# Attention by token tile: squares, sums and strips of the first half moved, products of the groups in another order

## The chip, the cores and the metric

One Trainium2 chip. The kernel runs on 8 cores, each on its own sequence of 256 tokens, with no exchange between them. The metric is the device time in microseconds of the slowest core.

## What is computed

The reference applies four blocks with residuals to x (8 sequences, 256 tokens, 128 features): a Mamba-like block, a mixture of 8 experts and a shared one, latent attention, and the same mixture again. The change lies in attention alone, which is, cut to what matters:

```python
xh = x.reshape(b, t, H, HD).transpose(0, 2, 1, 3)      # H = 16 heads of HD = 8
q_c = xh through W_DQ, W_UQ;  q_c_norm = _rms_norm(q_c, q_norm_w)
q = jnp.concatenate([q_c_norm, q_c_norm @ W_QR.T], axis=-1)
k_c, v_c = xh through W_DKV, W_UKV;  k_c_norm = _rms_norm(k_c, k_norm_w)
k = jnp.concatenate([k_c_norm, xh @ W_KR.T], axis=-1)
scores = jnp.einsum('bhqd,bhkd->bhqk', q, k) * scale
attn = softmax(scores + causal)
ctx = jnp.einsum('bhqk,bhkd->bhqd', attn, v_c);  out = ctx @ W_O.T
```

The x that goes in is layer-normalised first, and out is added to it.

## The kernel before, in words

Each core has C = 2 token tiles of 128 rows. The 16 heads form NG = 4 groups of HG = 4 heads. TensorE runs an order written out by hand (`attn_pe`), and so do ScalarE (`attn_act`), VectorE (`attn_dve`) and GpSimd; they meet through semaphores alone. PS are the eight PSUM banks.

First half of attention (groups 0 and 1) and second half (groups 2 and 3), called b = 0 and 1 in the code:
- `attn_pe` transposes each token tile (L986) and multiplies it with `w_all`, which gives for every group queries, keys and values in one product (L989). Eleven filler products `keep_clock(11, 5)` (L720) follow; they compute nothing that is used.
- ScalarE squares queries and keys (L606, `squares`), VectorE sums by head (L1439, `mean_squares`), ScalarE takes logarithm and root (L614, L618), VectorE forms normalised keys and queries (L1448, L1449, `keys`) and adds the second term of the keys (L1455, `rotated`).
- Every key and query is kept as a sum of a rounded high part (ScalarE, L623, L627) and a low part (VectorE L1461 for the first half's keys, GpSimd L437, L442 for the rest). TensorE transposes these pads (L996). ScalarE also writes values (L633).
- Each head of a group has 32 lanes. So that one product serves four heads, the transposed keys are laid out as strips `k_z`: one strip for each head, zero elsewhere. ScalarE (L640, L686), VectorE (L1468) and GpSimd (L449) write them. ScalarE first copies groups 2 and 3 (L680) and the lower half of group 1 (L677) out of PSUM for GpSimd, which can't read it there.

Then for each group g, on TensorE: masks and scores for the maxima (L1007 and L1037 for the first token tile, narrow; L1020 and L1046 for the second, wide); VectorE takes the maxima (L1482, L1485) and writes them in two parts into the query pad (L1490, L1493); TensorE transposes queries with maxima (L996) and ScalarE copies them out (L649); scores less maxima, wide (L1071) and narrow (L1081); ScalarE's exponentials (L697, L702); GpSimd clears the future in `probs` (L456, `hide_future`, for groups 0 to 2; group 3 is masked on TensorE, L1075, L1084); products with values (L1100, `values`), copied out by ScalarE or VectorE (L654, L1520); transposes back (L1155 for groups 0 and 1, L1166 for groups 2 and 3), division by the sums and addition to X (L1503, L1507, L1514). Two more runs of filler products (L720) surround the transposes for the next block.

The semaphores that decide are set in lines such as these:

```python
pe.wait_ge(s_kt, 1)       # second_mask(1): groups 2 and 3 copied out of bank 5
pe.wait_ge(s_ot, g)       # values(g), 0 < g < 3: the one bank of outputs is free
```

Of the kernel before, what the change touches and what calls it, by code (L numbers as in the profile page):

```python
# [30 lines left out]
def hybrid_kernel(nc, x, front_w, gate_in_w, mamba_w, moe_w, latent_w, low_w, w_o_t, out):  # L31
# [22 lines left out]
    with ExitStack() as ctx:  # L54
# [195 lines left out]
        def o_bank(g):  # L250
            return 7 if g < NG - 1 else 3
# [34 lines left out]
        def projected(bank, n):  # L286
            return PS[:, bank:bank + n, :].rearrange("p i (c n) -> p (i c) n", c=C)[:, :, 0:(NSEC + 1) * HG * HD]
# [4 lines left out]


# [53 lines left out]
        def _(pool):  # L347
# [103 lines left out]
            def hide_future(g):  # L451

                pairs = [[0, HG], [1, P]]
                for c, at_ in enumerate((0, T)):
                    pool.wait_ge(s_exp, 2 * g + c + 1)
                    pool.affine_select(out=probs[:, g % 3, :, at_:at_ + P], in_=probs[:, g % 3, :, at_:at_ + P],  # L456
# [29 lines left out]
        def _(act):  # L486
# [104 lines left out]
            def attn_act():  # L591
# [11 lines left out]

                def squares(b):
                    act.wait_ge(s_qkvm_ps, b + 1)
# [3 lines left out]
                def log(b):  # L609
                    act.wait_ge(s_ss, b + 1)  # L610
                    act.wait_ge(s_rms_eps, 1)
                    for c in range(C):
                        own = part(ss, b)[:, c:TILES // 2:C, :, :]
# [15 lines left out]
                def value_columns(b):  # L629

                    act.wait_ge(s_k2, C * (b + 1))
                    for c in range(C):
                        act.activation(part(v_pad, b)[:, c:TILES // 2:C, :, 0:HD], section(b, 2)[:, c:TILES // 2:C],  # L633
# [22 lines left out]
                squares(0)  # L656
                rows_back()
# [4 lines left out]
                squares(1)  # L662
                act.wait_ge(s_pads, 5)
                key_high(0)
                query_high(0)
                log(1)
                value_columns(0)
                root(1)
# [45 lines left out]
        def _(pe):  # L714
# [262 lines left out]
            def attn_pe():  # L977
# [4 lines left out]
                for half in range(2):  # L982
                    for c in range(C):
# [3 lines left out]
                        for i in (2 * half, 2 * half + 1):  # L987
                            o = PS[:, i, c * 2 * P:c * 2 * P + (NSEC + 1) * HG * HD].rearrange("p (s n) -> p s n", s=NSEC + 1)
                            mm = pe.matmul(o, acc[:, rows(c)], w_all[:, :, HG * i:HG * (i + 1), :].rearrange("p s j e -> p s (j e)"),  # L989
                                           start=True, stop=True)  # L990
                    mm.then_inc(s_qkvm_ps, 1)
                keep_clock(11, 5)

                def turn_pad(pad, bank, at_, g):
                    for c in range(C):
                        mm = pe.transpose(PS[:, bank, at_ + c * P:at_ + (c + 1) * P],  # L996
                                          pad[:, C * g + c, :, :].rearrange("p j s -> p (j s)"), eye)
# [60 lines left out]
                def scores(g):  # L1058
# [18 lines left out]
                    mm.then_inc(s_e_ps, 1)  # L1077
                    if 0 < g < NG - 1:
                        pe.wait_ge(s_exp, 2 * g)
# [496 lines left out]
```

## Time and profile before

| | |
|---|---|
| median of 3 runs | 114.86 us (114.67 to 115.03) |
| the profiled execution, its own time | 115.21 us |
| its span (slowest core, core 7) | 113.5 us (cores: 111.9 to 113.5) |
| TensorE, products | 106.6 us busy (94%) |
| TensorE, weight loads | 89.2 us (79%) |
| VectorE | 79.8 us (70%) |
| ScalarE | 77.9 us (69%) |
| GpSimd | 51.7 us (46%) |
| chain that ended last | TensorE 82%, VectorE 6%, ScalarE 6% of the span |

All times in the trace are microseconds from the start of the span. Attention lies between about 55.7 and 80.2. PE is TensorE, PEld its weight loads, DVE VectorE, ACT ScalarE, POOL GpSimd. Matmuls overlap in their pipeline: several rows' durations can be longer together than the time that passes from the first start to the next. The chain of waits counts no time twice.

### The profile page before, as it was taken

Reading aid. Unit: us, or ns where it says so; the run is one execution under the profiler, and the core shown is the slowest. Engines: PE = TensorE matmul, PEld = TensorE weight load, DVE = VectorE, ACT = ScalarE, POOL = GpSimd, SP = SyncE. Lnnn points to the kernel's source line nnn. Section 1 sums busy time; section 2 is a strip of 40 time slices with the busy share of each in tenths; the row PEclk is TensorE's granted clock in tenths of the full one; section 3 lists DMA queues with packets and bytes.
Section 4 is the critical chain, followed back from the end, with each engine's and each line's share of the span. In section 5 each row is a group of like instructions: output and inputs, shape, how many; then the busy total and the mean of one; then the engine's idle time right before and its main releaser. Section 6 shows DMA issues by size and latency. Waiting matters only on the chain.

```text
span 113.5 us, 2340 instructions; the slowest of 8 cores (111.9 to 113.5 us)
## 1 busy us (share of the span) xinstructions
PE 106.6 (94%) x812; PEld 89.2 (79%) x812; DVE 79.8 (70%) x225; ACT 77.9 (69%) x176; POOL 51.7 (46%) x76
## 2 busy tenths in 40 slices
PE   5999999999999999999999789999989999999990
PEld 2378689877999999999775355667469999999980
DVE  2564699776487469999756968944655895796782
ACT  2455734529899999978267875785287987767740
POOL 6388004999999988999601385460000000000000
PEclk9999999999999888999999999999999999889999
DMA  1960059972673291000000000000000003600001
GB/s 49 132 207 0 0 152 363 273 215 116 194 259 114 9 304 56 3 6 0 0 0 0 3 0 6 0 0 0 6 0 0 0 3 116 262 0 0 0 0 46
DMA packets 3083, 8.20 MB, mean 72 GB/s; under 512 B 608, under 2 KB 1280, under 8 KB 3072
## 3 DMA queue, kind: packets, MB, share of 16 engines
q1 hardware_dynamic: 2768, 7.86, 22.7%
q10 hardware_dynamic: 304, 0.20, 0.9%
q8 instruction: 6, 0.10, 0.3%
q14 instruction: 5, 0.04, 0.1%
HBM read 7.91 MB, written 0.15 MB: 71 GB/s over the span
## 4 chain that ended last, share of the span: by engine, by line
PE 82%; DVE 6%; ACT 6%; issue 2%; DVEq 1%; POOL 1%; ACTq 0%; POOLq 0%
PE PS L901 8%; PE PS L935 8%; PE PS L906 8%; PE PS L720 8%; PE PS L902 8%; PE PS L937 8%; PE PS L936 8%; PE PS L1100 3%; PE PS L1081 2%; PE PS L996 2%; PE PS L748 2%; PE PS L1071 2%; PE PS L1046 1%; PE PS L769 1%; ACT L489 1%
## 5 line engine op out<-in xcount | busy, mean ns | idle before, releaser
L1338 DVE TENSOR_TENSOR h_lo<-PS,h_hi 128x512 fp32r<-128x512 f32 x34 | 23.1, 685 | 9.8 <-ACT PS L571 9.5
L356 POOL TENSOR_TENSOR w_lo<-raw,w_hi 128x512 fp32r<-128x512 f32 x18 | 22.9, 1288 | 8.9 <-ACT w_hi L501 8.3
L570 ACT ACTIVATE h_hi<-PS 128x512 fp32r<-128x512 f32 (+1 forms) x38 | 22.3, 586 | 5.4 <-PE PS L906 5.3
L901 PE MATMUL PS<-XH,w_hi 128*128 128x256 f32 x72 | 20.9, 291 | 0.4 <-DVE XH L1330 0.4
L935 PE MATMUL PS<-h_hi,w_hi 128*128 128x256 f32 x72 | 20.7, 288 | 0.0
L571 ACT ACTIVATE PS<-PS 128x512 f32<-128x512 f32 x34 | 20.7, 609 | 0.0
L906 PE MATMUL PS<-XL,w_hi 128*128 128x256 f32 x72 | 20.7, 288 | 0.0
L937 PE MATMUL PS<-h_lo,w_hi 128*128 128x256 f32 x72 | 20.5, 285 | 0.0
L936 PE MATMUL PS<-h_hi,w_lo 128*128 128x256 f32 x72 | 20.5, 285 | 0.0
L902 PE MATMUL PS<-XH,w_lo 128*128 128x256 f32 x72 | 20.5, 285 | 0.0
L901 PEld LDWEIGHTS PS<-XH,w_hi 128*128 128x128 f32 x72 | 14.1, 196 | 0.6 <-DVE XH L1330 0.6
L935 PEld LDWEIGHTS PS<-h_hi,w_hi 128*128 128x128 f32 x72 | 14.1, 195 | 0.2
L902 PEld LDWEIGHTS PS<-XH,w_lo 128*128 128x128 f32 x72 | 14.1, 196 | 0.0
L906 PEld LDWEIGHTS PS<-XL,w_hi 128*128 128x128 f32 x72 | 14.1, 196 | 0.0
L937 PEld LDWEIGHTS PS<-h_lo,w_hi 128*128 128x128 f32 x72 | 14.1, 195 | 0.0
L936 PEld LDWEIGHTS PS<-h_hi,w_lo 128*128 128x128 f32 x72 | 14.1, 195 | 0.0
L720 PE MATMUL PS<-still 128*128 128x512 bf16 (+1 forms) x43 | 12.8, 438 | 1.3 <-DVE still L1265 1.3
L720 PEld LDWEIGHTS PS<-still 128*128 128x128 bf16 x43 | 4.4, 109 | 6.0 <-issue 2.2
L501 ACT CAST w_hi<-raw 128x512 fp32r<-128x512 f32 x12 | 7.4, 631 | 1.8 <-DMA raw<-moe_w 1.8
L1394 DVE TENSOR_TENSOR acc<-acc,gy 128x256 f32<-128x256 f32 x14 | 7.4, 526 | 0.1
L1389 DVE TENSOR_TENSOR gy<-gates_b,PS 128x256 f32<-128x256 f32 x14 | 5.8, 414 | 1.7 <-DMA gates_b<-gates_d 0.9
L456 POOL TENSOR_SCALAR_AFFINE_SELECT probs<-probs 128x512 f32<-128x512 f32 x6 | 3.8, 635 | 3.9 <-ACT probs L697 2.3
(238 smaller groups left out, 203.0 us busy)
## 6 DMA issues: line engine op xcount, KB each, us to landing
raw<-moe_w SPq DMA_DIRECT2D x9, 512.0 KB, 4.6
gates_b<-gates_d SPq DMA_DIRECT2D x2, 768.0 KB, 5.7
mamba_s<-mamba_w SPq DMA_DIRECT2D x1, 662.0 KB, 5.8
gates_b<-gates_d SPq DMA_DIRECT2D x2, 256.0 KB, 4.2
w_gate_s<-gate_in_w SPq DMA_DIRECT2D x1, 128.0 KB, 4.4
front_s<-front_w SPq DMA_DIRECT2D x1, 67.0 KB, 3.2
front_s<-front_w ACTq DMA_DIRECT2D x1, 67.0 KB, 3.7
X<-x SPq DMA_DIRECT2D x1, 64.0 KB, 2.1
```

Source lines behind the costliest of these rows:

```text
L356: pool.tensor_tensor(w_lo[:, k, part, :], raw[:, k, part, :], w_hi[:, k, part, :].bitcast(F32), ALU.subtract).then_inc(s_w_lo, 1)
L501: act.copy(w_hi[:, k, part, :], raw[:, k, part, :]).then_inc(s_hi_a, 1)
L570: act.activation(h_hi[:, n % RING, cols], PS[:, n % RING, cols], ACT.Silu)
L571: act.activation(whole(n, cols), PS[:, n % RING, cols], ACT.Silu).then_inc(m_hi[m], 1)
L720: pe.matmul(PS[:, bank, 0:cols], still[:, 0:P], still[:, 0:cols], start=True, stop=True)
L901: pe.matmul(o, hi, XH[:, :], start=True, stop=False)
L902: pe.matmul(o, lo, XH[:, :], start=False, stop=False)
L906: return pe.matmul(o, hi, XL[:, :], start=False, stop=True)
L935: pe.matmul(o, hi, a_hi, start=h == 0 and i == 0, stop=False)
L936: pe.matmul(o, lo, a_hi, start=False, stop=False)
L937: mm = pe.matmul(o, hi, a_lo, start=False, stop=h == 1 and i == 1)
L1338: dve.tensor_tensor(h_lo[:, n % RING, cols], whole(n, cols), h_hi[:, n % RING, cols].bitcast(F32), ALU.subtract).then_inc(m_lo[m], 1)
```

## The change

It has five parts.

1. The products of attention lie in PSUM by token tile: bank c holds tile c of groups 0 and 1, and 2 + c that of groups 2 and 3. Pads are indexed by `tile_of(g, c)`.
2. In the first half, squares, sums and the small epsilon are made for each token tile apart, tile 0's as soon as its two products end. `rows_back`, the copy of X, moves behind the second half's squares.
3. VectorE forms the second half's keys ahead of and between its two strips of group 0. ScalarE does the second half's logarithm between rounding the keys and the queries of the first, and rounds the second half's keys ahead of group 1's strips; the values of the second half come behind the copy for GpSimd (L677).
4. TensorE's order of scores and values: the function `scores` is cut into `wide_scores` and `narrow_scores`; narrow scores come after the next group's second maxima, wide scores of the next group ahead of values; the values of groups 1 and 2 come after all scores, ahead of the first transposes back. Group 2's outputs get bank 6. ScalarE copies out groups 0 and 3, VectorE groups 1 and 2.
5. GpSimd's clearing of a narrow strip of groups 0 and 1 also waits until the maxima of two groups further are written (`s_nm`).

The diff, its core:

```diff
--- before.py
+++ after.py
@@ -250,3 +250,3 @@
         def o_bank(g):
-            return 7 if g < NG - 1 else 3
+            return (7, 7, 6, 3)[g]
...
@@ -292,2 +292,5 @@
+
+        def tile_of(g, c):
+            return 4 * (g // 2) + 2 * c + g % 2
@@ -455,2 +458,5 @@
                     pool.wait_ge(s_exp, 2 * g + c + 1)
+                    if c == 1 and g + 2 < NG:
+
+                        pool.wait_ge(s_nm, 2 * (g + 3))
                     pool.affine_select(out=probs[:, g % 3, :, at_:at_ + P], in_=probs[:, g % 3, :, at_:at_ + P],
@@ -603,4 +609,9 @@
+                def tile_squares(c):
+                    act.wait_ge(s_qkvm_ps, c + 1)
+                    act.activation(sq[:, 2 * c:2 * c + 2, :], projected(0, 2)[:, 2 * c:2 * c + 2, 0:2 * HG * HD], ACT.Square,
+                                   scale=HD ** -0.5).then_inc(s_sq, 1)
+
                 def squares(b):
-                    act.wait_ge(s_qkvm_ps, b + 1)
+                    act.wait_ge(s_qkvm_ps, C + 1)
                     act.activation(sq[:, 4 * b:4 * b + 4, :], projected(2 * b, 2)[:, :, 0:2 * HG * HD], ACT.Square,
@@ -609,6 +620,6 @@
                 def log(b):
-                    act.wait_ge(s_ss, b + 1)
-                    act.wait_ge(s_rms_eps, 1)
                     for c in range(C):
-                        own = part(ss, b)[:, c:TILES // 2:C, :, :]
+                        act.wait_ge(s_ss, C + 1 if b else c + 1)
+                        act.wait_ge(s_rms_eps, c + 1)
+                        own = part(ss, b)[:, 2 * c:2 * c + 2, :, :]
                         act.activation(own, own, ACT.Ln, bias=rms_eps[:, c:c + 1]).then_inc(s_sslg, 1)
...
@@ -655,4 +666,4 @@
-                squares(0)
-                rows_back()
+                for c in range(C):
+                    tile_squares(c)
                 log(0)
@@ -662,8 +673,9 @@
                 squares(1)
+                rows_back()
                 act.wait_ge(s_pads, 5)
                 key_high(0)
+                log(1)
                 query_high(0)
-                log(1)
+                root(1)
                 value_columns(0)
-                root(1)
                 act.wait_ge(s_pads, 6)
@@ -671,8 +683,8 @@
                 turned_queries(0)
-                turned_keys(1)
                 key_high(1)
                 query_high(1)
-                value_columns(1)
                 act.wait_ge(s_kz_d, 2)
                 act.copy(k_t[P // 2:P, 1, :], PS[P // 2:P, 4, T:2 * T]).then_inc(s_kt1, 1)
+                value_columns(1)
+                turned_keys(1)
                 turned_queries(1)
@@ -689,4 +701,2 @@
                 for g in range(NG):
-                    if g >= 2:
-                        values_out(g - 2)
                     wide_, narrow = e_banks(g)
@@ -700,2 +710,4 @@
                         queries_out(g + 1)
+                    if g == 2:
+                        values_out(0)
                     act.wait_ge(s_e_ps, 2 * g + 2)
@@ -987,6 +999,9 @@
                         for i in (2 * half, 2 * half + 1):
-                            o = PS[:, i, c * 2 * P:c * 2 * P + (NSEC + 1) * HG * HD].rearrange("p (s n) -> p s n", s=NSEC + 1)
+                            at_ = (i % 2) * T
+                            o = PS[:, 2 * half + c, at_:at_ + (NSEC + 1) * HG * HD].rearrange("p (s n) -> p s n", s=NSEC + 1)
                             mm = pe.matmul(o, acc[:, rows(c)], w_all[:, :, HG * i:HG * (i + 1), :].rearrange("p s j e -> p s (j e)"),
                                            start=True, stop=True)
-                    mm.then_inc(s_qkvm_ps, 1)
+                        if half == 0:
+                            mm.then_inc(s_qkvm_ps, 1)
+                mm.then_inc(s_qkvm_ps, 1)
                 keep_clock(11, 5)
...
@@ -1090,4 +1109,6 @@
-                    if 0 < g < NG - 1:
-                        pe.wait_ge(s_ot, g)
+                    if g == 1:
+                        pe.wait_ge(s_ot, 1)
+                    if g == 2:
+                        pe.wait_ge(s_exp, 2 * g + 2)
                     for c in range(C):
...
@@ -1134,3 +1155,3 @@
                 first_maxima(2)
-                scores(0)
+                wide_scores(0)
                 second_mask(2)
@@ -1138,5 +1159,6 @@
                 queries_less_max(1)
+                narrow_scores(0)
                 first_mask(3)
                 first_maxima(3)
-                scores(1)
+                wide_scores(1)
                 second_mask(3)
@@ -1144,10 +1166,15 @@
                 queries_less_max(2)
+                narrow_scores(1)
+                wide_scores(2)
                 values(0)
-                scores(NG - 2)
-                queries_less_max(NG - 1)
-                values(NG - 3)
-                scores(NG - 1)
+                queries_less_max(3)
+                narrow_scores(2)
+                wide_scores(3)
+                narrow_scores(3)
+                values(1)
+                values(2)
                 pe.wait_ge(s_exp, 2 * (NG - 2) + 1)
-                pe.wait_ge(s_ot, 2)
+                pe.wait_ge(s_ot, 1)
+                pe.wait_ge(s_ot_d, 1)
                 for g in range(2):
@@ -1156,3 +1183,2 @@
                 mm.then_inc(s_or, 1)
-                values(NG - 2)
                 values(NG - 1)
@@ -1161,5 +1187,5 @@
                     if g == NG - 2:
-                        pe.wait_ge(s_ot_d, 1)
+                        pe.wait_ge(s_ot_d, 2)
                     else:
-                        pe.wait_ge(s_ot, NG - 1)
+                        pe.wait_ge(s_ot, 2)
                     for c in range(C):
@@ -1428,12 +1454,22 @@
             def attn_dve():
-                for c in range(C):
+                def row_stats(c):
                     dve.wait_ge(s_x2_ps, c + 1)
                     dve.bn_stats(ln_st[:, c, :], turned[:, c, :]).then_inc(s_stats, 1)
+
+                def row_moments(c):
                     dve.wait_ge(s_stats, C * 2 + c + 1)
                     dve.bn_aggr(ln_mv[:, c, :], ln_st[:, c, :]).then_inc(s_mv, 1)
-                dve.wait_ge(s_mv, C * 3)
-                dve.tensor_scalar(rms_eps[:, :], ln_mv[:, :, 1], LN_EPS, RMS_EPS, ALU.add, ALU.mult).then_inc(s_rms_eps, 1)
+
+                def row_eps(c):
+                    dve.wait_ge(s_mv, C * 2 + c + 1)
+                    dve.tensor_scalar(rms_eps[:, c:c + 1], ln_mv[:, c, 1:2], LN_EPS, RMS_EPS, ALU.add, ALU.mult).then_inc(s_rms_eps, 1)
+
+                def tile_mean_squares(c):
+                    dve.wait_ge(s_sq, c + 1)
+                    dve.tensor_reduce(ss[:, 2 * c:2 * c + 2, :, :].rearrange("p t s j -> p t (s j)"),
+                                      sq[:, 2 * c:2 * c + 2, :].rearrange("p t (n e) -> p t n e", e=HD),
+                                      AX.X, ALU.add).then_inc(s_ss, 1)
                 def mean_squares(b):
-                    dve.wait_ge(s_sq, b + 1)
+                    dve.wait_ge(s_sq, C + 1)
                     dve.tensor_reduce(part(ss, b).rearrange("p t s j -> p (t s j)"),
...
@@ -1469,3 +1505,10 @@
-                mean_squares(0)
+                row_stats(0)
+                row_moments(0)
+                row_eps(0)
+                row_stats(1)
+                tile_mean_squares(0)
+                row_moments(1)
+                row_eps(1)
+                tile_mean_squares(1)
                 keys(0)
@@ -1474,6 +1517,7 @@
                 key_low(0)
+                keys(1)
                 dve.wait_ge(s_pads, 6)
-                turned_keys(0, (2, 3))
-                keys(1)
+                turned_keys(0, (2,))
                 rotated(1)
+                turned_keys(0, (3,))
                 for g in range(NG):
...
@@ -1515,2 +1559,7 @@
+                def values_out(g):
+                    dve.wait_ge(s_pv, g + 1)
+                    dve.tensor_copy(o_t[:, g, :], PS[:, o_bank(g), 0:T]).then_inc(s_ot_d, 1)
+
+                values_out(1)
                 sums(0)
@@ -1518,4 +1567,3 @@
                 added(0)
-                dve.wait_ge(s_pv, NG - 1)
-                dve.tensor_copy(o_t[:, NG - 2, :], PS[:, o_bank(NG - 2), 0:T]).then_inc(s_ot_d, 1)
+                values_out(2)
                 sums(1)
```

Where the rows of a program stand, at two places. ScalarE, from the rounding of the first half's keys on, before (`ss` are the sums, `k_t` the copies for GpSimd; the names of the waits follow the rows):

```order
L633 ACTIVATE v_pad<-PS,row_rs 128x2x4x8 [waits s_k2]
L618 ACTIVATE ss<-ss 128x32 [waits s_sslg]
L640 CAST k_z<-PS 32x256 [waits s_kt_ps,s_pads]
L640 CAST k_z<-PS 32x256
L644 CAST q_t<-PS 128x256 [waits s_qt_ps]
L640 CAST k_z<-PS 32x256 [waits s_kt_ps]
L640 CAST k_z<-PS 32x256
L623 CAST k_pad<-k 128x16x16 [waits s_k2]
L627 CAST q_pad<-q 128x32x8 [waits s_q1]
L633 ACTIVATE v_pad<-PS,row_rs 128x2x4x8 [waits s_k2]
L633 ACTIVATE v_pad<-PS,row_rs 128x2x4x8
L677 COPY k_t<-PS 64x256 [waits s_kz_d]
```

The same place now:

```order
L651 CAST k_z<-PS 32x256 [waits s_kt_ps,s_pads]
L651 CAST k_z<-PS 32x256
L655 CAST q_t<-PS 128x256 [waits s_qt_ps]
L634 CAST k_pad<-k 128x16x16 [waits s_k2]
L638 CAST q_pad<-q 128x32x8 [waits s_q1]
L687 COPY k_t<-PS 64x256 [waits s_kz_d]
L644 ACTIVATE v_pad<-PS,row_rs 128x8x8 [waits s_k2]
L644 ACTIVATE v_pad<-PS,row_rs 128x8x8
L651 CAST k_z<-PS 32x256 [waits s_kt_ps]
L651 CAST k_z<-PS 32x256
L655 CAST q_t<-PS 128x256 [waits s_qt_ps]
L692 COPY k_t<-PS 128x512 [waits s_kt_ps]
```

The second pair of strips (group 1's) moved from ahead of the second half's rounding (L634) to behind its values.

TensorE at the end of attention, from the last scores on, before:

```order
L1084 MATMUL PS<-mask_st,ident_b 128x512
L1155 MATMUL PS<-ident,o_t 128x128 x4
L1100 MATMUL PS<-probs,v_pad 32x256 x4
L1100 MATMUL PS<-probs,v_pad 32x128 x4
L1100 MATMUL PS<-probs,v_pad 32x256 x4
L1100 MATMUL PS<-probs,v_pad 32x128 x4
L1166 MATMUL PS<-ident,o_t 128x128 x4
```

and now:

```order
L1103 MATMUL PS<-mask_st,ident_b 128x512
L1121 MATMUL PS<-probs,v_pad 32x256 x4
L1121 MATMUL PS<-probs,v_pad 32x128 x4
L1121 MATMUL PS<-probs,v_pad 32x256 x4
L1121 MATMUL PS<-probs,v_pad 32x128 x4
L1182 MATMUL PS<-ident,o_t 128x128 x4
L1121 MATMUL PS<-probs,v_pad 32x256 x4
L1121 MATMUL PS<-probs,v_pad 32x128 x4
L1192 MATMUL PS<-ident,o_t 128x128 x4
```

The values of groups 1 and 2 now stand between the last scores and the first transposes back (L1155, now L1182); before, group 1's stood ahead of the last scores and group 2's behind these transposes.

## Rows read from the trace of the kernel before

**Rows 1.** The cores: span and mean granted TensorE clock of the slowest.

```profile
core 7: 113.5 us, clock 0.977
```

**Rows 2.** Busy time by stretch: PE, PEld, DVE, ACT, POOL; PEclk, DMA share, GB/s.

```profile
63.00:66.00 3.00, 2.16 (x14) 1.26 (x14) 2.67 (x7) 2.67 (x9) 1.40 (x4) 1.00 0.01 3
...
70.00:75.00 5.00, 4.98 (x48) 3.30 (x46) 4.38 (x7) 3.71 (x7) 2.54 (x4) 1.00 0.00 0
```

**Rows 3.** The chain that ended last (start, us, what), start of attention.

```profile
57.27 0.39 ACT sq L606
...
57.68 0.43 DVE ss L1439
...
58.14 0.51 ACT ss L614 x2
```

**Rows 4.** Timeline of TensorE: start, us, what, [idle before <-releaser].

```profile
58.15 2.54 PE L720 MATMUL PS<-still 128*128 128x512 bf16 x11
60.87 0.66 PE L996 MATMUL PS<-ident,k_pad 128*128 128x128 f32 x4 [0.17 <-DVE k_pad L1461]
...
66.36 0.47 PE L1037 MATMUL PS<-k_z,q_t 128*128 128x512 f32 x1 [0.38 <-POOL k_z L449]
66.67 0.39 PE L1020 MATMUL PS<-mask_ts,ident_b 128*128 128x256 bf16 x2
```

**Rows 5.** The chain, filler products at the end of attention.

```profile
81.67 1.29 PE PS L720 x6
```

**Rows 6.** Timeline of ScalarE, strips, queries, rounding and copy.

```profile
61.62 0.75 ACT L640 CAST k_z<-PS 32x256 fp32r<-32x256 f32 x2
...
62.66 0.75 ACT L640 CAST k_z<-PS 32x256 fp32r<-32x256 f32 x2
63.63 0.40 ACT L623 CAST k_pad<-k 128x256 fp32r<-128x256 f32 x1 [0.23 <-DVE k L1455]
...
65.57 0.59 ACT L680 COPY k_t<-PS 128x512 f32<-128x512 f32 x1
```

**Rows 7.** Timeline of VectorE, strips and second half's keys.

```profile
61.63 0.88 DVE L1468 CAST k_z<-PS 32x256 fp32r<-32x256 f32 x2 [0.82 <-PE PS L996]
...
63.13 0.47 DVE L1455 SCALAR_TENSOR_TENSOR k<-PS,row_rs,k 128x64 f32<-128x64 f32 x2
```

**Rows 8.** The chain, groups' products to the last transposes of attention.

```profile
68.33 0.50 PE PS L1071 x4
...
73.12 0.79 PE PS L1100 x16
73.91 0.43 PE PS L1071 x4
...
79.79 0.44 PE PS L1166 x2
```

**Rows 9.** Timeline of TensorE, first transposes back and values.

```profile
77.26 0.60 PE L1155 MATMUL PS<-ident,o_t 128*128 128x128 f32 x4
77.79 1.51 PE L1100 MATMUL PS<-probs,v_pad 128*32 128x256 f32 x32
```

**Rows 10.** Timeline of VectorE, group 2's outputs copied.

```profile
78.73 0.42 DVE L1520 COPY o_t<-PS 128x256 f32<-128x256 f32 x1
```

**Rows 11.** Timelines of VectorE (maxima written) and GpSimd (strips, one mask).

```profile
68.80 0.21 DVE L1490 SCALAR_TENSOR_TENSOR q_pad<-neg_max 128x8 fp32r<-128x8 f32 x1
69.04 0.18 DVE L1493 TENSOR_TENSOR q_pad<-neg_max,q_pad 128x8 fp32r<-128x8 f32 x1
...
71.60 0.49 DVE L1493 TENSOR_TENSOR q_pad<-neg_max,q_pad 128x8 fp32r<-128x8 f32 x1
...
65.41 3.57 POOL L449 CAST k_z<-k_t 32x256 fp32r<-32x256 f32 x8 [0.42 <-ACT k_t L677]
...
71.44 0.64 POOL L456 TENSOR_SCALAR_AFFINE_SELECT probs<-probs 128x512 f32<-128x512 f32 x1 [0.76 <-ACT probs L702]
```

**Rows 12.** Busy time by stretch, columns as in rows 2.

```profile
98.00:102.00 4.00, 4.00 (x32) 4.00 (x32) 3.77 (x10) 2.60 (x5) 0.00 (x0) 0.82 0.08 34
```

More of the change, by code:

```diff
@@ L286, in projected @@
         def projected(bank, n):
-            return PS[:, bank:bank + n, :].rearrange("p i (c n) -> p (i c) n", c=C)[:, :, 0:(NSEC + 1) * HG * HD]
+            return PS[:, bank:bank + n, :].rearrange("p c (i n) -> p (c i) n", i=2)[:, :, 0:(NSEC + 1) * HG * HD]
         def section(b, s):
@@ L632, in value_columns @@
                     for c in range(C):
-                        act.activation(part(v_pad, b)[:, c:TILES // 2:C, :, 0:HD], section(b, 2)[:, c:TILES // 2:C],
+                        act.activation(part(v_pad, b)[:, 2 * c:2 * c + 2, :, 0:HD], section(b, 2)[:, 2 * c:2 * c + 2],
                                        ACT.Copy, scale=row_rs[:, c:c + 1]).then_inc(s_v, 1)
@@ L996, in turn_pad @@
                         mm = pe.transpose(PS[:, bank, at_ + c * P:at_ + (c + 1) * P],
-                                          pad[:, C * g + c, :, :].rearrange("p j s -> p (j s)"), eye)
+                                          pad[:, tile_of(g, c), :, :].rearrange("p j s -> p (j s)"), eye)
                     return mm
@@ L1056, in queries_less_max, with wide_scores @@
                     turn_pad(q_pad, 3, 0, g).then_inc(s_q2_ps, 1)
-                def scores(g):
+                def wide_scores(g):
                     wide, narrow = e_banks(g)
@@ L1077, in scores, with narrow_scores @@
                     mm.then_inc(s_e_ps, 1)
+                def narrow_scores(g):
+                    narrow = e_banks(g)[1]
+                    masked = g == NG - 1
                     if 0 < g < NG - 1:
@@ L1099, in values @@
                             strip = slice(SLOT * j, SLOT * (j + 1))
-                            mm = pe.matmul(PS[strip, o_bank(g), c * P:T], v_pad[:, C * g + c, j, :],
+                            mm = pe.matmul(PS[strip, o_bank(g), c * P:T], v_pad[:, tile_of(g, c), j, :],
                                            probs[:, g % 3, j, c * T:c * P + T], start=c == 0, stop=c == C - 1)
@@ L1454, in rotated @@
                     for c in range(C):
-                        dve.scalar_tensor_tensor(part(k2, b)[:, c:TILES // 2:C], section(b, 3)[:, c:TILES // 2:C],
-                                                 row_rs[:, c:c + 1], part(k1, b)[:, c:TILES // 2:C],
+                        dve.scalar_tensor_tensor(part(k2, b)[:, 2 * c:2 * c + 2], section(b, 3)[:, 2 * c:2 * c + 2],
+                                                 row_rs[:, c:c + 1], part(k1, b)[:, 2 * c:2 * c + 2],
                                                  ALU.mult, ALU.add).then_inc(s_k2, 1)
@@ L1488, in attn_dve @@
                     dve.wait_ge(s_max, 2 * (g + 1))
-                    nm_hi, nm_lo = (q_pad[:, C * g:C * (g + 1), :, 3 * HD + a] for a in range(2))
+                    nm_hi, nm_lo = (q_pad[:, tile_of(g, 0):tile_of(g, 1) + 1:2, :, 3 * HD + a] for a in range(2))
                     dve.scalar_tensor_tensor(nm_hi.bitcast(F32R), neg_max[:, g, :, :], 1.0, neg_max[:, g, :, :],
```

## The prediction, made before the changed kernel was run

> **What bounds the kernel now.** I looked first at the cores [rows 1]: the last one ends at 113.5 us at a mean clock of 0.977. The profiled execution took 115.21 us, 1.7 us more than the span and 0.35 us over the median of the runs shown (114.86). The diff touches only attention, so the next view was busy time by stretch [rows 2]: TensorE is busy for 4.98 of the 5 us from 70 to 75, but for only 2.16 of the 3 us from 63 to 66. Attention has two halves with different limits. In the first, TensorE waits for a chain through ScalarE and VectorE; in the second it is the limit itself. The chain that ended last [rows 3] shows the start of the first half: squares, their sum, logarithms; roots and keys follow, and at 60.87 TensorE, idle for 0.17, begins the first key transposes [rows 4]. The same rows show the later hold: group 1's first scores start at 66.36, behind GpSimd's strips, and the second mask at 66.67. From 68.33 on, where the first scores less their maxima begin [rows 8], that chain stays on TensorE up to the last copy of attention. All that follows attention is computed from data already on the chip, so what is gained there should reach the end.
>
> **The first chain.** Before, one square over both token tiles starts at 57.27 and the logarithms end at 58.14 + 0.51 = 58.65 [rows 3]. Now tile 0's square, sum and logarithm run while TensorE still forms tile 1's products. Behind those, at 57.27, stand a square, a sum and a logarithm of half the size. No row shows the halves: each lies between about 0.2 (the smallest VectorE instructions, 0.18 and 0.21 in [rows 11]) and the full row (0.39, 0.43). The logarithms are two equal instructions in one row, so one is 0.26; for square and sum I take 0.29 each, the middle. The logarithms then end at 57.27 + 0.29 + 0.29 + 0.26 with three hand-overs of 0.03, so 58.20: a gain of 0.45, between 0.25 and 0.63.
>
> It isn't paid out whole. TensorE holds eleven filler products from 58.15 [rows 4]. Six of them take 1.29 [rows 5], so eleven end at 58.15 + 2.37 = 60.52. The key transposes start there, **0.35 us** sooner, and no gain over that passes; the lower bound is 0.25.
>
> **ScalarE's queue is the next limit.** Group 0's two strips and its queries start 0.35 sooner than in [rows 6], at 61.27, and ScalarE is free for the second half's keys at 61.27 + (62.66 - 61.62) = 62.31. VectorE forms these keys now between its own two strips rather than behind both: a strip (half of 0.88 [rows 7]) from 61.28 to 61.73, then a drain and 0.47 for the two products, to about 62.27. The rounding starts at 62.34 rather than 63.63, 1.29 sooner. From there to the copy of groups 2 and 3 took 65.57 - 63.63 = 1.94. Group 1's two strips, which stood ahead of the rounding, now stand inside (0.75 and 0.02 to the next), so the copy starts at 62.34 + 1.94 + 0.77 = 65.05 and lands 0.59 later, at 65.64. TensorE's second mask of group 1 waits for that copy: 65.68 rather than 66.67. The old holder, GpSimd's strips, moves with the rounding, 66.36 - 1.29 = 65.07, and the queries of group 1, just ahead of the copy on ScalarE, allow the first scores at 65.19; both come before the copy. So three quarters of the 1.29 survive, and the new holder is ScalarE: a gain of **0.99 us** here and at the subtracted scores (68.33 to 67.34). Bounds: 0.6, if ScalarE leaves gaps at every change of work (two strips more could cost 0.4), and 1.29, if it leaves none.
>
> **The groups' products.** From 68.33 TensorE has the same instructions in another order. The wide scores of groups 0 and 1 take 0.50 each in the chain (one stands), those of group 2 take 0.43 [rows 8]: the difference is a wait for the queries' copy. The new order ends it for group 1, **0.07**; group 0's stays. GpSimd's mask of a narrow strip now waits for the maxima of two groups on, and behind it on GpSimd stands the next wide mask; the products with values wait for both. The maxima of group 2 were written at 71.60 + 0.49 = 72.09 [rows 11]; less 0.99 and the overlap of 0.3 this is 70.8, the mask ends near 71.5, and group 0's products, which started at 73.12, come at 73.12 - 1.06 + 0.43 (wide scores now ahead) = 72.5. A cover of 1.0; without it, each us that the mask is late would cost one. For group 1 the cover is larger, as its products move behind all scores. So it costs nothing. What it buys: the small subtraction of maxima took 0.49 with a mask running and ended with it (72.09 and 72.08), against 0.18 without [rows 11]. VectorE saves 0.3 twice, off the path while TensorE is full.
>
> The Trainium skill (SBUF — State Buffer, "Who interferes with whom") has the rule that a VectorE instruction with two SBUF inputs is fully blocked while a GpSimd instruction that reads SBUF runs. By that rule the trace agrees, and the same mechanism speaks against the change in rival 1.
>
> **The tail gives some back.** Before, the transposes of groups 0 and 1 (77.26) stood ahead of group 2's product with values. Now it stands ahead of them: half of the 1.51 row [rows 9], 0.75. The transposes start at 77.26 - 0.99 - 0.07 + 0.75 = 76.95. VectorE then makes sums, quotients and additions of this half, and only behind them the copy of group 2. Before, that copy ended at 78.73 + 0.42 = 79.15 [rows 10], 1.89 behind the transposes, hidden under group 3's products. Now 76.95 + 1.89 = 78.84, and TensorE waits for it: group 2's pair of transposes at 78.88, group 3's at 79.10. Before, the last pair started at 79.79 [rows 8]. The gain at the end of attention is 79.79 - 79.10 = **0.69 us**. Had this copy been free, the last pair would come 79.79 - 77.26 - 0.75 = 1.78 behind the first transposes, at 78.73, a gain of 1.06; that is the other bound.
>
> Sum: 0.35 becomes 0.99 by the order of ScalarE's and VectorE's queues, plus 0.07, less 0.37 in the tail: 0.69. On the profiled execution 115.21 - 0.69 = 114.52; on the median 114.17. I forecast **114.2 us**.
>
> **Rivals.** (1) VectorE's wait for GpSimd takes the gain. GpSimd's strip copies ended at 65.41 + 3.57 = 68.98 [rows 11]; they hang on the copy of groups 2 and 3 and end only 0.5 sooner. Group 1's two small writes come 1.0 sooner, at 67.8 instead of 68.80, and fall into copies of 0.45 each (3.57 over eight). Waiting one out costs up to 0.45, and TensorE's queries stand behind: 0.69 - 0.45 = 0.24, or 114.6. For it: the write at 68.80 took 0.21, longer than its 0.18 neighbour, and ended at 69.01, with the copy. Against: TensorE reaches these transposes only near 68.4, some 0.3 after. Chance 0.13.
> (2) The tail isn't held by VectorE's copy: 1.06, or 113.8; with the upper bound of the queue (0.3 more) 113.5. For it: everything but that one copy is early. Against: in VectorE's order the copy plainly stands behind the addition. Chance 0.12.
> (3) Slower: TensorE's clock. From 98 to 102 the granted clock of the slowest core was 0.82 [rows 12]: 0.18 x 4 = 0.72 us of work at the upper level (2.4 GHz) lost. One such stretch more would just take the gain; from two on (1.44, less 0.69) the kernel is slower by 0.75, at 115.6. For it: core 7 shows such a stretch at full load, and TensorE's load gets denser. Against: two more at once is much. Chance 0.06.
> (4) The queues bring nothing beyond the first chain, as if strips and keys kept their distance: 0.35 gained and 0.37 lost in the tail would be nothing, but TensorE's fewer holes keep some; 114.5. Against: the order shows the moved rows. Chance 0.04, on the border.
>
> **How the numbers follow.** About 0.3% (0.34 us) is what a measurement of this kernel can tell from no change. The likeliest case (0.69) has 0.65; with rival 2 (0.12) and rival 4 (0.04) faster has 0.81, the same 0.13 from rival 1, slower 0.06 from rival 3. The range goes from rival 2's 113.7 to rival 1's 114.6.
>
> **What the profile would show.** Right: key transposes directly behind the fillers; no hold for GpSimd before group 1's first scores, but one for the copy of groups 2 and 3 before the second mask; the small subtraction at about 0.2 in groups 2 and 3; a wait for VectorE's copy of group 2 at the end. Wrong: subtracted scores starting less than 0.7 sooner against the start of attention (the queue), over 0.3 lost between them and the first transposes of values beyond the 0.75 (the loop), or a lower clock.

## The result, and the profile after

The changed kernel takes 114.20 us (median of 9 runs, 114.00 to 114.42) against 114.70 for the kernel before in 9 runs beside it. The ratio is 0.9950, with a 95% interval of 0.9938 to 0.9962: 0.44 to 0.71 us faster. A second comparison on another chip gave 114.18 against 114.88, ratio 0.9946 (0.9928 to 0.9963). The forecast was 114.2 us, 0.69 less than before. The medians differ by 0.50 and the ratio stands for 0.57; the 0.69 lies near the upper end of the interval.

The slowest core of eight is a noisy ruler for half a microsecond, so attention itself is measured here too: on TensorE, from the start of the first transpose of the block (L986 before, L998 now) to the start of the transposes for the next block (L892, now L904). The first and the last row of this stretch, before on core 7 and then now on core 6:

```profile
55.73 0.30 PE L986 MATMUL PS<-ident,acc 128*128 128x128 f32 x1
...
82.80 0.52 PE L892 MATMUL PS<-ident,xn 128*128 128x128 f32 x2
55.90 0.30 PE L998 MATMUL PS<-ident,acc 128*128 128x128 f32 x1
...
82.32 0.52 PE L904 MATMUL PS<-ident,xn 128*128 128x128 f32 x2
```

The stretch is 27.07 or 27.08 us on all eight cores before and 26.40 to 26.43 on all eight now: 0.66 us less. From there to the end of the span it is 30.0 to 30.2 on cores 0 to 3 before, whose clock was 0.996 or more, and on all eight now, so the 0.66 passes to the end. In the first five runs below, one die of the chip (cores 0 to 3) had a lower clock, 0.94 or 0.83, so their whole times aren't given and the stretch is read on cores 4 to 7; one of the seven executions of run 10 (124.68) was of that kind too and is left out of its ratio.

The profile after is of core 6, the slowest. Its attention starts at 55.90 rather than 55.73, so 0.17 is to be taken off before a time is set beside the rows of before ("after the shift" below).

```profile
core 6: 112.4 us, clock 1.000
```

Busy time in the stretches of [rows 2], shifted by 0.17. TensorE is busy for 2.85 us where it was for 2.16, and for 4.82 where it was for 4.98:

```profile
63.17:66.17 3.00, 2.85 (x18) 1.67 (x19) 2.39 (x5) 2.90 (x10) 1.94 (x5) 1.00 0.01 3
70.17:75.17 5.00, 4.82 (x51) 3.40 (x50) 3.04 (x8) 3.91 (x8) 2.90 (x5) 1.00 0.00 0
```

The chain that ended last, in the first half (start, us, what), against [rows 3]:

```profile
57.44 0.28 ACT sq L612
57.73 0.02 issue
57.75 0.30 DVE ss L1469
58.05 0.02 issue
58.07 0.31 ACT ss L625
```

A square, a sum and a logarithm of half the size stand behind tile 1's products. The logarithms end at 58.38, which is 58.21 after the shift, against 58.65.

TensorE around the second half of the keys and the first scores of group 1, against [rows 4]:

```profile
58.33 2.54 PE L732 MATMUL PS<-still 128*128 128x512 bf16 x11
60.70 0.60 PE L1011 MATMUL PS<-ident,k_pad 128*128 128x128 f32 x4
61.58 0.66 PE L1011 MATMUL PS<-ident,q_pad 128*128 128x128 f32 x4 [0.28 <-POOL q_pad L445]
...
65.45 0.47 PE L1052 MATMUL PS<-k_z,q_t 128*128 128x512 f32 x1
65.84 0.39 PE L1035 MATMUL PS<-mask_ts,ident_b 128*128 128x256 bf16 x2
...
67.50 0.50 PE L1086 MATMUL PS<-q_t,k_z 64*128 64x256 f32 x4
```

Key transposes follow the fillers without a hole, 0.34 sooner. A new wait of 0.28 stands behind them, for GpSimd's low part of the queries. The second mask (L1035) is at 65.67 after the shift instead of 66.67, and the subtracted scores at 67.33 instead of 68.33. ScalarE's queue, against [rows 6]:

```profile
62.28 0.37 ACT L655 CAST q_t<-PS 128x256 fp32r<-128x256 f32 x1
62.64 0.40 ACT L634 CAST k_pad<-k 128x256 fp32r<-128x256 f32 x1
62.95 0.40 ACT L638 CAST q_pad<-q 128x256 fp32r<-128x256 f32 x1
63.37 0.37 ACT L687 COPY k_t<-PS 64x256 f32<-64x256 f32 x1
63.76 0.52 ACT L644 ACTIVATE v_pad<-PS,row_rs 128x64 f32<-128x64 f32 x2
64.17 0.73 ACT L651 CAST k_z<-PS 32x256 fp32r<-32x256 f32 x2
64.93 0.37 ACT L655 CAST q_t<-PS 128x256 fp32r<-128x256 f32 x1
65.20 0.59 ACT L692 COPY k_t<-PS 128x512 f32<-128x512 f32 x1
```

No idle time is noted at any of them: ScalarE has no hole from the copy of group 0's queries to the copy of groups 2 and 3. What starts this queue's second half is VectorE. Three of its rows (the second half's normalised keys, the first strip, the second term of the keys):

```profile
61.09 0.29 DVE L1484 TENSOR_TENSOR k<-PS,ss 128x128 f32<-128x128 f32 x1 [0.54 <-ACT ss L629]
...
61.61 0.42 DVE L1504 CAST k_z<-PS 32x256 fp32r<-32x256 f32 x1
62.12 0.48 DVE L1491 SCALAR_TENSOR_TENSOR k<-PS,row_rs,k 128x64 f32<-128x64 f32 x2
```

The keys are ready at 62.60, and ScalarE rounds them (L634) from 62.64. Among the groups' products the chain leaves TensorE twice, for a copy of group 2's queries by ScalarE and of group 3's by VectorE. The first of the two:

```profile
71.64 0.38 ACT q_t L660
...
72.06 0.50 PE PS L1086 x4
```

The tail, TensorE first, then VectorE, against [rows 9, 10]:

```profile
77.12 0.63 PE L1182 MATMUL PS<-ident,o_t 128*128 128x128 f32 x4
77.68 0.86 PE L1121 MATMUL PS<-probs,v_pad 128*32 128x256 f32 x16
79.09 0.66 PE L1192 MATMUL PS<-ident,o_t 128*128 128x128 f32 x4 [0.55 <-DVE o_t L1562]
...
77.79 0.26 DVE L1547 RECIPROCAL den<-PS 128x16 f32<-128x16 f32 x1 [0.81 <-PE PS L1182]
78.08 0.29 DVE L1551 TENSOR_TENSOR o_r<-PS,den 128x128 f32<-128x128 f32 x1
78.41 0.29 DVE L1558 TENSOR_TENSOR X<-X,o_r 128x128 f32<-128x128 f32 x1
78.62 0.42 DVE L1562 COPY o_t<-PS 128x256 f32<-128x256 f32 x1
```

The last transposes are held for 0.55 by VectorE's copy of group 2, which stands behind the addition. From the subtracted scores to the first transposes back it is 9.62 us instead of 8.93.

### The profile page after: what moved, and what is told of

Read it like the earlier page. It is cut to its first block, busy times and chain, and to the rows that moved or that the text cites. A ratio compares the mean times of both kernels' runs of the same rounds, so it can differ in the third digit from the quotient of the medians.

```text
span 112.4 us, 2347 instructions; the slowest of 8 cores (111.0 to 112.4 us)
## 1 busy us (share of the span) xinstructions
PE 105.3 (94%) x812; PEld 87.4 (78%) x812; DVE 80.0 (71%) x228; ACT 77.9 (69%) x176; POOL 51.8 (46%) x76
## 4 chain that ended last, share of the span: by engine, by line
PE 72%; DVE 9%; ACT 7%; DMA 6%; issue 3%; POOL 0%; DVEq 0%; ACTq 0%; POOLq 0%
PE PS L732 8%; PE PS L947 7%; PE PS L913 6%; PE PS L948 6%; PE PS L918 6%; PE PS L949 6%; PE PS L914 6%; DMA gates_b<-gates_d 4%; PE PS L1121 2%; DMA gates_d<-gates_t 2%; PE PS L1011 2%; PE PS L760 2%; PE PS L1086 2%; DVE acc L1420 1%; PE PS L781 1%
## 5 line engine op out<-in xcount | busy, mean ns | idle before, releaser
L913 PE MATMUL PS<-XH,w_hi 128*128 128x256 f32 x72 | 20.4, 284 | 0.4 <-DVE XH L1356 0.4
L914 PE MATMUL PS<-XH,w_lo 128*128 128x256 f32 x72 | 20.0, 279 | 0.0
L947 PEld LDWEIGHTS PS<-h_hi,w_hi 128*128 128x128 f32 x72 | 13.5, 188 | 0.9 <-DVE h_lo L1364 0.7
L913 PEld LDWEIGHTS PS<-XH,w_hi 128*128 128x128 f32 x72 | 13.5, 188 | 0.6 <-DVE XH L1356 0.6
L918 PEld LDWEIGHTS PS<-XL,w_hi 128*128 128x128 f32 x72 | 13.5, 188 | 0.0
L914 PEld LDWEIGHTS PS<-XH,w_lo 128*128 128x128 f32 x72 | 13.5, 188 | 0.0
L948 PEld LDWEIGHTS PS<-h_hi,w_lo 128*128 128x128 f32 x72 | 13.5, 188 | 0.0
L949 PEld LDWEIGHTS PS<-h_lo,w_hi 128*128 128x128 f32 x72 | 13.5, 188 | 0.0
```

The lines of the kernel that those rows point to most:

```text
L913: pe.matmul(o, hi, XH[:, :], start=True, stop=False)
L914: pe.matmul(o, lo, XH[:, :], start=False, stop=False)
L918: return pe.matmul(o, hi, XL[:, :], start=False, stop=True)
L947: pe.matmul(o, hi, a_hi, start=h == 0 and i == 0, stop=False)
L948: pe.matmul(o, lo, a_hi, start=False, stop=False)
L949: mm = pe.matmul(o, hi, a_lo, start=False, stop=h == 1 and i == 1)
```

## The experiments

In all of them the measure is the stretch called attention above, read on cores 4 to 7, which agree within 0.06 us in each run. Line numbers in the diffs are left out; each starts from the changed kernel.

**1. VectorE's copy of group 2 ahead of the division.**

```diff
                 values_out(1)
+                values_out(2)
                 sums(0)
                 divided(0)
                 added(0)
-                values_out(2)
```

> The changed kernel, with VectorE's copy of group 2's outputs moved ahead of the sums and division of groups 0 and 1. Measure: attention from its first transposes to the first transposes of the next block on TensorE, 27.07 us before the change and 26.41 with it. Theory (the tail is held by this copy, which stands behind the addition on VectorE): the hold of 0.55 before the last four transposes goes, the last two then wait for ScalarE's copy of group 3, at 1.78 to 1.9 behind the first transposes back; attention 26.05 to 26.15, whole kernel 0.8 to 1.0 below before. Rival (the copy only moves the wait, as the division then comes later and holds the addition): attention 26.3 to 26.4.

Measured: 26.12 to 26.16. TensorE's timeline, core 7, has no hold left:

```profile
76.24 0.63 PE L1182 MATMUL PS<-ident,o_t 128*128 128x128 f32 x4
76.80 0.86 PE L1121 MATMUL PS<-probs,v_pad 128*32 128x256 f32 x16
77.58 1.00 PE L1192 MATMUL PS<-ident,o_t 128*128 128x128 f32 x4
```

The place of one copy was worth 0.27 us. It costs nothing where it stands in this run: on core 7 the copy ends at 76.74, and the division, which waits for the transposes, starts at 76.90.

**2. The groups' products in the order of before, the first half as changed.**

```diff
-            return (7, 7, 6, 3)[g]
+            return 7 if g < NG - 1 else 3
...
-                    if c == 1 and g + 2 < NG:
-                        pool.wait_ge(s_nm, 2 * (g + 3))
...
-                wide_scores(0)
+                scores(0)
                 second_mask(2)
                 second_maxima(2)
                 queries_less_max(1)
-                narrow_scores(0)
...
-                narrow_scores(3)
-                values(1)
-                values(2)
+                scores(NG - 1)
```

TensorE's rows from `first_mask(2)` on, and the copies on ScalarE and VectorE, are those of the kernel before.

> The changed kernel with the groups' products, their copies and GpSimd's masks in the order of before, everything up to the first subtracted scores as in the change. Theory (the whole gain is made ahead of the subtracted scores, and the new order of the products gives 0.3 of it back in the tail): subtracted scores still 11.6 behind the start of attention, attention 26.05 to 26.15, which is 0.3 better than the change. Rival (the new order is what lets TensorE run full behind an earlier start, because VectorE's writes of maxima would wait for GpSimd's masks): attention 26.5 or more, worse than the change.

Measured: 26.05 or 26.06, with subtracted scores 11.58 to 11.60 behind the start (11.59 in the change, 12.60 before). The gain of the first half is 1.01 and arrives whole. The new order of the products costs 0.35 of it, and run 1 gets 0.27 of these back by the place of one copy.

**3. The reverse: the first half in the order of before.** Squares, sums, logarithms, strips and the copy of X go back; the banks and the small epsilon by token tile stay, and so does GpSimd's wait.

```diff
-                for c in range(C):
-                    tile_squares(c)
+                squares(0)
+                rows_back()
                 log(0)
...
                 turned_queries(0)
+                turned_keys(1)
                 key_high(1)
                 query_high(1)
+                value_columns(1)
...
+                turned_keys(0, (2, 3))
                 keys(1)
-                turned_keys(0, (2,))
                 rotated(1)
-                turned_keys(0, (3,))
```

> The changed kernel with the first part of attention (squares, sums, logarithms, strips and keys on ScalarE and VectorE) in the order of before, the banks and the groups' products as in the change. Theory (the front alone carries the gain): subtracted scores 12.6 behind the start as before, and attention 27.07 - 0.07 + 0.37 = 27.37, slower than before the change. Rival (the new order of the products is worth something by itself): attention below 27.0.

Measured: 27.41 to 27.43, subtracted scores at 12.60: slower than the kernel before by 0.35. It has the same hold in the tail (core 4):

```profile
79.82 0.66 PE L1187 MATMUL PS<-ident,o_t 128*128 128x128 f32 x4 [0.55 <-DVE o_t L1550]
```

Runs 2 and 3 add up: -1.01 and +0.35 make -0.66, the whole change. The banks by token tile cost nothing that shows.

**4. Without GpSimd's wait for the maxima.**

```diff
-                    if c == 1 and g + 2 < NG:
-                        pool.wait_ge(s_nm, 2 * (g + 3))
```

> The changed kernel without GpSimd's wait for the maxima of two groups further. Theory of the prediction (VectorE's small writes are off the path while TensorE is full): the writes of groups 2 and 3 take 0.4 to 0.5 instead of 0.17, and attention stays at 26.4 to 26.5. Rival (in the new order of products VectorE has no slack left, so that every wait for a mask is paid, 0.3 each): attention 26.7 to 27.1.

Measured: 26.79 or 26.80, 0.39 more than the change. The time is the rival's. VectorE, then GpSimd, on core 7:

```profile
69.71 0.64 DVE L1531 SCALAR_TENSOR_TENSOR q_pad<-neg_max 128x8 fp32r<-128x8 f32 x1
70.38 0.17 DVE L1534 TENSOR_TENSOR q_pad<-neg_max,q_pad 128x8 fp32r<-128x8 f32 x1
...
72.32 0.49 DVE L1531 SCALAR_TENSOR_TENSOR q_pad<-neg_max 128x8 fp32r<-128x8 f32 x1
...
69.68 0.64 POOL L459 TENSOR_SCALAR_AFFINE_SELECT probs<-probs 128x512 f32<-128x512 f32 x1 [0.44 <-ACT probs L711]
...
72.14 0.63 POOL L459 TENSOR_SCALAR_AFFINE_SELECT probs<-probs 128x512 f32<-128x512 f32 x1 [0.49 <-ACT probs L711]
```

A write of eight numbers for each partition takes 0.64 instead of 0.17, and ends 0.03 behind the mask (70.35 and 70.32). By the rule of the Trainium skill that was cited ahead (SBUF — State Buffer, "Who interferes with whom"), that a VectorE instruction with two SBUF inputs is blocked while a GpSimd instruction that reads SBUF runs, the trace agrees: both inputs of this instruction are `neg_max`, in SBUF.

Not each of the two waits is paid. Group 2's write is 0.47 longer, yet TensorE takes its queries up only 0.04 later against the start of attention. Group 3's writes then end 0.67 later (0.32 of it by the second wait), TensorE had 0.35 in hand there in the change (72.93 to 73.28), and now it waits:

```profile
73.07 0.44 PE L1008 MATMUL PS<-ident,q_pad 128*128 128x128 f32 x2 [0.27 <-DVE q_pad L1534]
```

These queries are 0.38 later, which is nearly the whole loss of 0.39: half of the 0.79 that the two writes lost.

**5. One square, sum and pair of logarithms over both tiles.**

```diff
-                for c in range(C):
-                    tile_squares(c)
+                squares(0)
...
-                        act.wait_ge(s_ss, C + 1 if b else c + 1)
+                        act.wait_ge(s_ss, b + 1)
...
-                tile_mean_squares(0)
                 row_moments(1)
                 row_eps(1)
-                tile_mean_squares(1)
+                mean_squares(0)
```

> The changed kernel with one square, one sum and one pair of logarithms behind both token tiles of the first half, as before. Attention takes 26.41 us with the change. Theory (the split is paid out up to the fillers' limit, and the queues pass it on whole): key transposes 5.14 behind the start instead of 4.80, subtracted scores 0.35 to 0.4 later, attention 26.75 to 26.85. Rival (the split's gain is swallowed, since query rounding or ScalarE's later queue holds the rest anyway): attention below 26.55.

Measured: 26.84 to 26.90, key transposes at 5.14 instead of 4.80, subtracted scores at 12.03 to 12.06 instead of 11.59. The split is worth 0.44, more than the 0.34 that the fillers let through to the key transposes and more than was expected. The second half's keys hang on ScalarE's roots and not on the fillers, so they follow the chain itself: VectorE's keys and ScalarE's rounding of them both start 0.43 or 0.44 later (rounding 7.17 behind the start of attention, for 6.74). So do the first half's queries (6.11, for 5.67), which wait for ScalarE and GpSimd.

**6. Group 1's strips ahead of the rounding on ScalarE.**

```diff
                 turned_queries(0)
+                turned_keys(1)
                 key_high(1)
                 query_high(1)
+                value_columns(1)
                 act.wait_ge(s_kz_d, 2)
...
-                value_columns(1)
-                turned_keys(1)
                 turned_queries(1)
```

> The changed kernel with ScalarE's order of strips and rounding as before: group 1's two strips ahead of the second half's rounding, the values ahead of the copy for GpSimd. VectorE stays as changed. Theory (the place of group 1's strips is what counts, as GpSimd's two strips for group 1 hang on the rounding and on the copy behind it): first scores of group 1 held by GpSimd again, attention 26.7 to 26.95. Rival of the prediction's own reasoning (ScalarE's queue is the limit and does the same total work ahead of the copy of groups 2 and 3, in either order): attention 26.4 to 26.5.

Measured: 26.95 to 26.97, 0.55 more. TensorE's timeline on core 7 shows GpSimd as the holder again:

```profile
63.99 0.66 PE L1011 MATMUL PS<-ident,k_pad 128*128 128x128 f32 x4 [0.23 <-POOL k_pad L440]
...
65.75 0.47 PE L1052 MATMUL PS<-k_z,q_t 128*128 128x512 f32 x1 [0.41 <-POOL k_z L452]
```

The copy of groups 2 and 3 is only 0.07 later than in the change, but the copy of group 1's lower half, of which GpSimd makes its strips, is 1.23 later. So the order inside ScalarE's queue matters though the work ahead of its last copy is the same.

**7. Both strips of group 0 ahead of the keys on VectorE.**

```diff
-                keys(1)
                 dve.wait_ge(s_pads, 6)
-                turned_keys(0, (2,))
+                turned_keys(0, (2, 3))
+                keys(1)
                 rotated(1)
-                turned_keys(0, (3,))
```

> The changed kernel with VectorE's order as before: both strips of group 0 ahead of the second half's keys. ScalarE stays as changed. Theory (sooner keys are what lets ScalarE's queue run without a hole): ScalarE idles 0.7 to 0.9 ahead of the second half's rounding, subtracted scores 0.7 to 0.8 later, attention 27.1 to 27.25, so no better than before the change. Rival (ScalarE's order gives most of it): attention 26.6 or less.

Measured: 27.18 to 27.22, 0.79 more. ScalarE on core 7 has the hole ahead of the second half's rounding:

```profile
61.34 0.37 ACT L655 CAST q_t<-PS 128x256 fp32r<-128x256 f32 x1
62.47 0.41 ACT L634 CAST k_pad<-k 128x256 fp32r<-128x256 f32 x1 [0.76 <-DVE k L1491]
```

Runs 5, 6 and 7 cost 0.44, 0.55 and 0.79, and together far more than the 1.01 that all of the first half brings: a part is worth its price only when the others stand. The place of the copy of X wasn't undone by itself, so its share isn't shown. With VectorE's old order (run 7) the changed kernel would be slower than the one before.

**8. The first half's queries rounded ahead of the second half's logarithm.**

```diff
                 key_high(0)
-                log(1)
                 query_high(0)
+                log(1)
                 root(1)
```

> The changed kernel with the first half's queries rounded ahead of the second half's logarithm on ScalarE. In the changed kernel's profile TensorE waits 0.28 for GpSimd's low part of these queries, and the query copy holds the second half's rounding. Theory (that wait is on the path): attention 0.1 to 0.3 less, 26.1 to 26.3. Rival (the logarithm is delayed by as much, and with it the second half's keys on VectorE, so the two ends cancel): 26.4 to 26.6.

Measured: 26.54 to 26.56, 0.14 more. TensorE no longer waits for the query pads, and waits for a strip instead (core 7):

```profile
60.35 0.66 PE L1011 MATMUL PS<-ident,q_pad 128*128 128x128 f32 x4
...
62.47 0.47 PE L1052 MATMUL PS<-k_z,q_t 128*128 128x512 f32 x1 [0.60 <-DVE k_z L1504]
```

The rival holds: queries and second-half keys both pass through this place of ScalarE, and the keys are the more urgent. The query transposes come 0.40 sooner, but the second half's roots, VectorE's keys and the rounding come 0.13 or 0.14 later, and that is what arrives. The change has the better order.

**9 to 11. Three kernels timed beside the one before, on one chip.** The kernel of run 2, the change unaltered, and the kernel of run 1.

> The kernel of e2_old_products once more, on a chip whose cores are hoped to be alike. Theory (attention 26.05 against 27.07 before and nothing else changed): 1.0 us below before, a ratio of 0.991, and 0.35 us below the changed kernel. Rival (the cores' own spread and the clock eat the difference): within 0.3% of the changed kernel.

> The changed kernel itself, unaltered, on the same chip as the neighbours. Theory: 0.65 us below before, a ratio of 0.994. Rival (some of the 0.65 that attention gains is lost later): 0.996 or more.

> The kernel of e1_copy_first once more. Theory (attention 26.13): 0.93 us below before, a ratio of 0.992, between the two neighbours and nearer to the old order of the products. Rival: no better than the change.

| kernel | attention | median | ratio to before | interval |
|---|---|---|---|---|
| before | 27.07 | 114.88 | | |
| the change | 26.41 | 114.18 | 0.9946 | 0.9928 to 0.9963 |
| first half alone (run 2) | 26.06 | 113.70 | 0.9906 | 0.9890 to 0.9922 |
| change, copy moved (run 1) | 26.14 | 113.73 | 0.9903 | 0.9879 to 0.9926 |

The times follow the stretch: 1.01 and 0.93 less in the stretch lie inside both intervals, though the medians differ by 1.18 and 1.15. Both variants beat the change and the kernel before. The intervals don't tell the two variants from each other, and the attention stretch gives the first half alone 0.08 of a lead.

**12. The first half alone, with GpSimd's wait.**

```diff
                     pool.wait_ge(s_exp, 2 * g + c + 1)
+                    if c == 1 and g + 2 < NG:
+                        pool.wait_ge(s_nm, 2 * (g + 3))
```

> The kernel of e2_old_products with GpSimd's wait for the maxima of two groups further. Without the wait the small writes of groups 2 and 3 take up to 0.5. Theory (in the old order of the products TensorE is behind VectorE, so these waits are covered): attention 26.0 to 26.1 as without. Rival (as in the new order, each is paid): attention 25.7 to 25.9, the best of all.

Measured: 25.99 to 26.01. The second small write of group 2 takes 0.18 with the wait; without it (run 9) 0.50:

```profile
69.87 0.18 DVE L1525 TENSOR_TENSOR q_pad<-neg_max,q_pad 128x8 fp32r<-128x8 f32 x1
```

```profile
69.86 0.50 DVE L1523 TENSOR_TENSOR q_pad<-neg_max,q_pad 128x8 fp32r<-128x8 f32 x1
```

Two waits of 0.32 taken away bring 0.06: in the old order of the products nearly all is covered, and in the new order (run 4) half was paid. With GpSimd's wait in both, the new order costs 0.41 (26.41 against 26.00); without it in either, 0.74 (26.80 against 26.06). This is the shortest attention measured; there is one whole time of it, 113.58.

## Why the prediction was right, and where it missed

The first chain: the logarithms were to end 0.45 sooner, and did so by 0.44 (58.21 for 58.20). The fillers' limit was to let 0.35 through to the key transposes; 0.34 came.

The next step, that strips and queries pass this 0.35 on, missed twice. The queries are rounded behind the second half's logarithm now, so GpSimd's low part and TensorE's query transposes moved by only 0.04 (61.41 after the shift, 61.45 before). And VectorE's first strip was to start at 61.28, but the second half's normalised keys stand ahead of it and wait for ScalarE's roots. The strip came at 61.44, and the second half's keys were ready at 62.43, not at 62.27. They hold the rounding: it starts 0.03 or 0.04 behind their end in the change and in runs 5, 7 and 8, and run 8, with its query transposes 0.40 sooner, has the rounding 0.13 later. So the rounding came at 62.47, and not at 62.34. It was balanced by a term of equal size on the other side: values and strips follow each other on ScalarE in 0.41, where the prediction carried over 0.54 from before. The copy of groups 2 and 3 was forecast for 65.05 and came at 65.03, the second mask at 65.68 and 65.67, the subtracted scores at 67.34 and 67.33. The path is right, two of its parts are off by 0.13 each, and that they cancel is luck.

ScalarE as the new holder is right. Its queries hold the first scores of group 1, which came at 65.28, 0.09 later than forecast. The copy of groups 2 and 3 holds the mask behind them: the mask starts 0.05 or 0.06 behind the end of this copy and 0.40 behind the scores, while in the kernel before and in runs 3 and 6, where the copy had long ended, it follows the scores by 0.31.

The groups' products: the sum to the first transposes back was forecast as 9.61, and 9.62 came. The reasons were in part wrong. The step that failed is that VectorE's saving is "off the path while TensorE is full". Run 4 shows 0.39 on the path: in the new order TensorE has only 0.35 in hand at group 3's queries, and GpSimd's wait is what keeps the new order from costing 0.7. That it costs nothing itself is right (run 12 even gains 0.06 from it). The waits for query copies haven't gone either, they moved: group 1's wide scores take 0.43 in the chain now, but those of groups 2 and 3 take 0.50, behind the copies by ScalarE and VectorE. Rival 1's mechanism did occur. The small write of group 1 took 0.38 and ended at 68.56, as GpSimd's copies did at 68.53; TensorE took up the query transposes at 68.75, after its own other work, so nothing was paid.

The tail is right in its mechanism. 1.89 from the transposes back to the end of the copy was 1.92, and the last transposes began at 78.92 for 78.88. Its price against a free copy was set at 0.37, and run 1 shows that the copy alone was worth 0.27; the other 0.10 isn't explained by a run.

The sum, 0.69, was measured as 0.66: by the runs 1.01 from the first half for 0.99, and 0.35 lost by the new order for 0.30 (0.37 less 0.07). That the time itself, 114.2, was hit is partly luck: the sum was taken from a median of 114.86 over three executions, and from the 114.70 over nine it would have given 114.0. Rivals 2 and 4 did not occur: the copy did hold, and the queues did pass on their gain. For rival 3, the clock was 0.995 or more on all cores. The range's lower end is called rival 2's 113.7, where that rival's own sum gives 113.8; nothing hangs on it.

## What to carry to other kernels

A change of several parts should be judged part by part: here the first half brought 1.01 us and the reordering of products took 0.35 of it back, for the sake of nothing that any run shows. Where several engines hand work around in a ring, an order on one of them pays only with the matching order on the others (runs 6 and 7). How much of a wait is paid depends on what the engine behind it has in hand: 0.06 of 0.63 in one order of the same products (run 12), 0.39 of 0.79 in the other (run 4). Follow the last copy into a final transpose back through its engine's program: what stands ahead of it there is on the path too.

## What the runs showed of the hardware

A small VectorE instruction with both inputs in SBUF was stretched to the end of GpSimd's running instruction, within 0.03 us, whichever of the two writes met it: 0.64 for 0.17 behind a mask (run 4), 0.50 for 0.18 (run 9), 0.38 for 0.18 behind a strip copy (after). The maximum, whose one input is in PSUM, was not stretched: the narrow one took 0.69 with GpSimd at rest (69.13 before), beside its strip copies (66.87 before) and beside a mask (70.62 after), the wide one 1.21 to 1.23 beside either. Attention on eight cores repeated within 0.03 us in one execution, while the cores' whole spans differed by 1.4 us, from 111.0 to 112.4; a difference of a few tenths can be read in the stretch and hardly in the time.
